# Cross attention: the maximum over twelve key chunks as contiguous elementwise maxima

## The diff under test

The maximum over the twelve chunks was three strided reductions of four chunks each, plus two joins. It becomes five elementwise maxima. The first takes chunks 0 to 3 against 4 to 7 (1792 elements a partition). The second folds the result's halves (896), the third and fourth take in chunks 8, 9 and then 10, 11 (896 each), and the last folds to 448. Every fold waits for the one before it. `top` grows from three to four rows of 448, and turning it waits for all five folds.

```diff
-    RING, PARTS, EXPS, CONTEXTS = 3, 3, 6, 3
-    CP, CE = LC // PARTS, LC // EXPS
+    RING, EXPS, CONTEXTS = 3, 6, 3
+    CE = LC // EXPS
+
+    FOLDS = ((4, 8, 4), (2, 0, None), (2, 10, 8), (2, 12, 10), (1, 0, None))
...
-    top = sb(f"{name}_top", [LP, PARTS, R])
+    top = sb(f"{name}_top", [LP, 4, R])
...
             def turn_top(n):
-                pe.wait_ge(s["joined"], (PARTS - 1) * (n + 1))
+                pe.wait_ge(s["joined"], len(FOLDS) * (n + 1))
...
-            def part_max(n, j):
-                dve.wait_ge(s["copied"], LC * n + CP * (j + 1))
-                nc.vector.tensor_reduce(top[:, j, :],
-                                        sc[:, n % 2, j * CP:(j + 1) * CP, :].rearrange("p c r -> p r c"),
-                                        AX_X, ALU.max).then_inc(s["part_max"], 1)
-
-            def join_max(n, j):
-                dve.wait_ge(s["part_max"], PARTS * n + j + 1)
-                if j > 1:
-                    dve.wait_ge(s["joined"], (PARTS - 1) * n + j - 1)
-                nc.vector.tensor_tensor(top[:, 0, :], top[:, 0, :], top[:, j, :], ALU.max).then_inc(s["joined"], 1)
+            def fold(n, j):
+
+                width, chunks, upper = FOLDS[j]
+                if chunks:
+                    dve.wait_ge(s["copied"], LC * n + chunks)
+                if j:
+                    dve.wait_ge(s["joined"], len(FOLDS) * n + j)
+                elif n > 0:
+
+                    dve.wait_ge(s["top_turned"], n)
+                lower = sc[:, n % 2, 0:width, :] if j == 0 else top[:, 0:width, :]
+                other = top[:, width:2 * width, :] if upper is None else sc[:, n % 2, upper:upper + width, :]
+                nc.vector.tensor_tensor(top[:, 0:width, :], lower, other, ALU.max).then_inc(s["joined"], 1)
...
             def largest(n):
-                for j in range(PARTS):
-                    part_max(n, j)
-                    if j:
-                        join_max(n, j)
+                for j in range(len(FOLDS)):
+                    fold(n, j)
```

More of the change, by code:

```diff
@@ L1784, in cross_attend @@
     with stage(nc, name, *[f"context_{u}" for u in range(CONTEXTS)], "keys_0", "keys_1", "set", "q", "q_high", "q_low",
-               "k_high", "k_low", "scores", "copied", "part_max", "joined", "top_turned", "negmax", "diag",
+               "k_high", "k_low", "scores", "copied", "joined", "top_turned", "negmax", "diag",
                "minus_max", "shifted", "probs", "mixed", "inverse", "inverse_high", "inverse_low", "spread",
```

## What the kernel has to compute

```python
q = (x @ Wq).reshape(B, S, HEADS, DIM_HEAD).transpose(0, 2, 1, 3)
k = (context @ Wk).reshape(B, L, HEADS, DIM_HEAD).transpose(0, 2, 1, 3)
v = (context @ Wv).reshape(B, L, HEADS, DIM_HEAD).transpose(0, 2, 1, 3)
attn = jnp.einsum('bhsd,bhld->bhsl', q, k) * scale
attn = jax.nn.softmax(attn, axis=-1)          # over L = 1500 keys
out = jnp.einsum('bhsl,bhld->bhsd', attn, v)
...
return out @ Wo + bo
```

## Baseline

| what | value |
|---|---|
| median of 3 runs | 2645.18 us |
| the profiled execution, its own span | 2642.5 us |
| busy over the span: PE, DVE, ACT, POOL | 79%, 64%, 38%, 31% |
| 1300 to 1600 us (layer 1): PE, DVE, ACT, POOL busy | 261.78, 266.71, 162.15, 71.36 us |
| 1600 to 1900 us (layer 1): the same | 261.97, 266.59, 161.61, 71.36 us |
| granted TensorE clock in both stretches | 0.95 |
| strided reductions, whole kernel | x108, 353.7 us, 3300 ns each |

### Its profile

One profiled execution on the slowest core, in us unless ns is written; L12 is line 12 of the kernel. 1 busy time (PEld: TensorE's weight loads), 2 busy tenths in 40 slices (PEclk: granted clock), 3 DMA queues, 4 the chain that ended last, 5 costly groups with the idle time before them and its releaser, 6 DMA issues. The chain is left out here.

```text
span 2642.5 us, 29826 instructions; the slowest of 8 cores (2598.5 to 2642.5 us)
## 1 busy us (share of the span) xinstructions
PE 2087.8 (79%) x10586; PEld 1573.5 (60%) x10586; DVE 1704.3 (64%) x2289; ACT 994.6 (38%) x1756; POOL 821.5 (31%) x734
## 2 busy tenths in 40 slices
PE   5999919999889997768889889889857645425777
PEld 4888819898777776755555555555525624415534
DVE  3555538877536665658988989989851359643661
ACT  2333312222167762335545545545512213112431
POOL 2370037766377763212222222222210103101210
PEclk9999955656689998869999999999976866566786
DMA  1000025433010000011111111111110020001200
GB/s 48 1 1 1 1 69 161 122 112 106 9 41 25 9 5 1 15 53 53 47 42 53 47 41 53 48 41 53 36 49 20 7 70 18 0 10 20 69 2 11
DMA packets 51285, 103.86 MB, mean 39 GB/s; under 512 B 13426, under 2 KB 32142, under 8 KB 51136
## 3 DMA queue, kind: packets, MB, share of 16 engines
q1 hardware_dynamic: 39482, 95.57, 12.2%
q10 hardware_dynamic: 11658, 6.39, 1.0%
HBM read 101.81 MB, written 0.14 MB: 39 GB/s over the span
## 5 line engine op out<-in xcount | busy, mean ns | idle before, releaser
L1862 PE MATMUL ps<-x_sc,x_tok 125*97 125x448 f32 x864 | 398.8, 595 | 0.0
L2029 DVE TENSOR_REDUCE x_top<-x_sc 125x448 f32<-125x1792 f32 x108 | 353.7, 3300 | 18.6 <-ACT x_sc L1977 18.0
L1982 ACT ACTIVATE x_sc<-x_sc 125x896 f32<-125x896 f32 x216 | 205.6, 952 | 357.6 <-DVE x_sc L2049 353.9
L2049 DVE TENSOR_TENSOR x_sc<-x_sc,ps 125x896 f32<-125x896 f32 x216 | 218.7, 1081 | 85.3 <-PE ps L1849 85.3
L1862 PEld LDWEIGHTS ps<-x_sc,x_tok 125*97 125x97 f32 x864 | 150.3, 183 | 150.0 <-issue 144.7
L1977 ACT COPY x_sc<-ps 125x448 f32<-125x448 f32 x432 | 212.3, 535 | 61.7 <-PE ps L1836 51.1
L1834 PE MATMUL ps<-x_q_high,x_k_high 96*125 96x448 f32 x432 | 182.0, 421 | 8.6 <-DVE x_q_low L2024 2.5
L1359 POOL TENSOR_TENSOR f_h_low<-f_h,f_h_high 128x448 fp32r<-128x448 f32 x128 | 155.2, 1225 | 60.0 <-ACT f_h_high L1391 58.0
L1932 POOL TENSOR_TENSOR x_diag<-ident,x_negmax 112x448 fp32r<-112x448 f32 x36 | 33.6, 932 | 425.6 <-DVE x_negmax L2041 425.6
L209 POOL TENSOR_SCALAR stat<-stat 112x4 f32<-112x4 f32 (+1 forms) x42 | 8.0, 191 | 500.4 <-DVE stat L194 415.1
L1836 PE MATMUL ps<-x_q_high,x_k_low 96*125 96x448 f32 x432 | 163.3, 378 | 0.0
(11 more groups left out here) (499 smaller groups left out, 4757.1 us busy)
## 6 DMA issues: line engine op xcount, KB each, us to landing
x_kT<-in_ctxT SPq DMA_DIRECT2D x68, 562.5 KB, 8.7
x_tok<-in_ctx SPq DMA_DIRECT2D x36, 568.4 KB
x_raw<-in_ctx SPq DMA_DIRECT2D x32, 568.4 KB
f_w<-in_L_ffn_ew SPq DMA_DIRECT2D x12, 256.0 KB
f_raw<-in_L_ffn_WfcT SPq DMA_DIRECT2D x10, 256.0 KB
f_raw<-in_L_ffn_WprojT SPq DMA_DIRECT2D x10, 256.0 KB
x_top_tok<-in_ctx SPq DMA_DIRECT2D x4, 568.4 KB
x_top_kT<-in_ctxT SPq DMA_DIRECT2D x4, 562.5 KB
```

The costliest lines, as they stand in the source:

```text
L1862: last = nc.tensor.matmul(g.ps[0:DC + 1, 3 + 2 * (n % 2), 0:R], tok[:, n % CONTEXTS, c, :], sc[:, n % 2, c, :], start=(c == 0), stop=(c == ...
L1982: nc.scalar.activation(part, part, ACT.Exp).then_inc(s["probs"], 1)
L2029: nc.vector.tensor_reduce(top[:, j, :], sc[:, n % 2, j * CP:(j + 1) * CP, :].rearrange("p c r -> p r c"), AX_X, ALU.max).then_inc(s["part_ ...
L2049: nc.vector.tensor_tensor(part, part, under(g.ps[0:LP, 4, 0:R], CE), ALU.add).then_inc(s["shifted"], 1)
```

## Forecast, written ahead of the run

The prediction took wide cross attention to alternate between TensorE's own work and its wait for VectorE's maximum. Gains of 3.5 us in 34 steps (119 us) and about 1.5 us at two first sequences gave 2645 - 122 = 2523 us, range 2492 to 2570.

## Timing with the edit

Faster: a run takes 4.9% less time than it did.

| | before | after |
|---|---|---|
| median | 2645.18 us | 2514.55 us (4 runs, 2499.12 to 2526.53) |
| ratio to before | | 0.951, 95% interval 0.942 to 0.959 |
| the profiled execution's span | 2642.5 us | 2511.7 us |
| 1300 to 1800 us: PE busy | 436.39 us | 485.70 us |
| 1300 to 1800 us: DVE busy | 444.44 us | 411.36 us |

The kernel is 130.6 us faster (4.9%). The prediction was 2523 us, within 2492 to 2570. In some runs the cores of one die ran at a lower clock and the time was some per cent longer; the ratios and their intervals leave such runs out.

What follows compares the result with a forecast made beforehand.

Steps and rivals of the forecast that it cites:

- VectorE's work: Wide cross attention, maximum of each step: five folds replace three reductions and two joins, 11.2 to 5.9 us, 5.3 us less.
- Of that only the wait comes back: Middle of TensorE's mix: of VectorE's 5.3 us saved a step, only TensorE's 3.1 us wait for the maximum is gained.
- just before TensorE arrives: In the step shown, the folds would end near 1603.8 us, ahead of TensorE finishing its mixes at 1604.1.
- the two first sequences: Sequences outside the 34 steps that have a following sequence; a gain of about 1.5 us at each was counted.
- The clock term: TensorE's clock, 0.95 over the wide cross attention steps: fewer stops should return up to another 0.8 us a step.
- The new limit: Shifts lie closer to the next scores, so ScalarE's early exponentials delay score copies and may keep part of the gain.
- The way to the other side: Folds with two contiguous SBUF operands run at half the assumed rate, cost about 11 us, save nothing; kernel at 2650 us.

## Afterwards

### Why the prediction was right, and what was mis-sized

**The main cause, in both halves.** In the middle of every step (one step is one sequence) TensorE waited for the maximum that VectorE made with strided reductions of 3.30 us each. It has to turn this maximum, that is transpose it, before its other work can go on. The change shortened that chain from 11.2 to 6.3 us. TensorE's idle time there fell from 3.1 to 0.46 us a step, and from 119.9 to 26.5 us in the whole kernel, which is 93 us. And TensorE's clock no longer fell to half behind the longer waits. That was worth 37 us (29 to 45): so much faster was the kernel before when only TensorE was kept busy in its wait with extra matmuls. Together that is 130 us, against 130.6 us measured; the match is closer than the 37 us are known. With 4.5 us a step of unused strided reductions put ahead of the folds, the wait and the fall of the clock came back and the kernel took 2633.95 us, against 2646.72 us before.

**VectorE's work (predicted 11.2 to 5.9 us a step): nearly right.** Measured were 6.3 us after the change. The folds of 896 and 448 took 1.09 and 0.63 us. The first, estimated at 2.0 us, took 2.03 us in every second step and 2.80 us in the others, 2.41 us on average. In the slow steps GpSimd was subtracting on SBUF operands at the same time. The estimate had looked at each instruction by itself.

**"Of that only the wait comes back": right as a bound, a little too large as a term.** The prediction counted TensorE's wait as the gain and not VectorE's saved work. Predicted were 3.1 us a step, measured 2.6. The folds were to end "just before TensorE arrives"; in the steps with the slow first fold they ended 0.8 us after. At the two first sequences, which have no mix ahead of the turn, 1.5 us each were counted, and TensorE's wait fell by 2.0 us (5.62 to 3.65) and by 1.8 us (5.48 to 3.65).

**The clock term: mis-sized.** With fewer stops TensorE's clock was to give something back. Predicted were up to 0.8 us a step, and the sum took 0.4 of it (3.5 less 3.1). Measured were 1.1 us. The mean clock itself pointed nearer: 0.05 of a step of 24.7 us is 1.2 us. But the mean of 0.95 over the stage hid that every second wait was 3.9 us long and was followed by 3.5 or 6 us at exactly half clock, while the 2.2 us waits between left it at full. The two errors of size are 0.5 us too much for the wait and 0.7 us too little for the clock. That they nearly cancel, so that 3.5 us a step stands against 2.6 + 1.1 = 3.7 us, is luck.

**The new limit (early exponentials delaying the score copies): it did not show.** From the first score pass of a sequence to the end of its last copy it took 9.55 us before (1591.08 to 1600.63) and 9.53 us after (1608.53 to 1618.06). What did appear is VectorE waiting 2.0 us a step for the eighth copied chunk. That cost nothing by itself in the steps with a 2.03 us first fold, whose turn found TensorE without idle time.

**The way to the other side (two SBUF operands at half rate, nothing saved): refuted.** 896 elements with both operands in SBUF took 1.09 us, as against 1.08 us with one in PSUM. The claim behind the change, that the stride is what costs, holds: with the same three reductions read in the order of memory (groups of four neighbours, so other groups than the softmax needs) each took 2.02 us in place of 3.30, and the kernel 2490.73 us. The reduce operation was not the slow part.

### What to carry to other kernels

A faster engine pays only for what another engine waited for it, so take the wait in front of the consumer, not the work saved, as the term. Here 4.9 us less work brought 2.6 us less waiting. Then look at that wait step by step and not by its mean: one that is long enough to halve TensorE's clock costs again behind it (here 1.7 or 2.9 us behind 3.9 us of waiting), and a shorter wait can save both. For a reduction over a strided axis, price the order of reading first. The same operation on contiguous data (2.02 us) cost as little as the elementwise maximum (2.03 us).

### What the runs showed of the hardware

- Idle time and the clock: after 2.2 us of idle time (and up to 2.9 us in the run with 3.4 us of VectorE work put back) TensorE's granted clock stayed at 1.00. After 3.9 us it was 0.50, for some 3.5 us in one case and some 6 us in another.
- A maximum over 1792 elements with both operands in SBUF took 2.03 us alone and 2.80 us where a GpSimd subtraction on SBUF operands, begun 0.2 us earlier, was still running. With reductions put ahead of it, so that it began after the subtraction, it took 2024 to 2028 ns all 36 times. Contiguous reductions, with one SBUF operand, never stretched: 2008 to 2022 ns over 108, one of them from 1517.42 to 1519.44 us with that same subtraction running from 1517.87 to 1519.01. The Trainium skill, "SBUF — State Buffer", SBUF: two separate sides, describes an exclusive lock on a port pair that VectorE with two SBUF inputs and GpSimd share. By that rule the fold would stand still until GpSimd ends. The trace agrees: 0.94 us of overlap, 0.8 us longer.
- The cost of a stride was not one price per element. With 1792 bytes between elements, groups of four took 3.30 us for 1792 elements (2.02 us contiguous), while groups of two took 1.11 us for 896, about what 896 elements take in an elementwise maximum (1.09 us). The same page of the Trainium skill, Door 1: The DMA port swizzle, says that each access crossing to a new 16-byte line pays a penalty. The groups of four agree, the groups of two do not, and there the measurement decides.
- The strided reduction also depended on its neighbours: 3.18 us with TensorE and ScalarE idle, 3.37 us with TensorE doing matmuls beside it, up to 3.42 us with ScalarE and TensorE both at work. Contiguous ones stayed within 2008 to 2022 ns. The cause is not shown.
- "VectorE: DVE Perf Modes", Rules for kernel authors, of the Trainium skill calls `tensor_reduce` the slowest VectorE operation and advises restructuring. Here a contiguous reduction (2.02 us) was no slower than an elementwise maximum (2.03 us) of as many elements; only the strided form was slow.
